# Transposed contexts laid out by numpy in place of turns on TensorE

**Profiler page.** One profiled execution on the slowest core, in us unless ns is written; L12 is line 12 of the kernel. 1 busy time (PEld: TensorE's weight loads), 2 busy tenths in 40 slices (PEclk: granted clock), 3 DMA queues, 4 the chain that ended last, 5 costly groups with the idle time before them and its releaser, 6 DMA issues. The chain is left out here.

```text
span 1754.9 us, 43816 instructions
## 1 busy us (share of the span) xinstructions
PE 1711.3 (98%) x14394; PEld 1492.7 (85%) x14394; DVE 1095.1 (62%) x2457; ACT 1055.0 (60%) x2675; POOL 764.1 (44%) x787
## 2 busy tenths in 40 slices
PE   7999999999999999999999999999999899998997
PEld 5888898888888898989898989888887688885886
DVE  5666666666666666666666666666665488884222
ACT  4667575666666666666665756566665476773221
POOL 3616252534344352526162626253433366664243
PEclk8999999999999999999999999999999999999999
DMA  4303131312212121213030303131220466664682
GB/s 148 92 13 97 31 81 34 72 49 57 58 48 64 42 73 33 76 30 83 22 90 16 96 24 85 36 74 37 68 56 8 123 185 197 194 190 137 216 324 71
DMA packets 110174, 150.56 MB, mean 86 GB/s; under 512 B 27912, under 2 KB 75788, under 8 KB 109648
## 3 DMA queue, kind: packets, MB, share of 16 engines
q1 hardware_dynamic: 103568, 135.97, 27.4%
q0 software_dynamic: 4480, 12.14, 1.8%
q10 hardware_dynamic: 1984, 0.92, 0.2%
HBM read 113.49 MB, written 37.04 MB: 86 GB/s over the span
## 5 line engine op out<-in xcount | busy, mean ns | idle before, releaser
L385 POOL TENSOR_TENSOR cs<-craw,cs 128x512 fp32r<-128x512 f32 x128 | 165.6, 1294 | 656.3 <-ACT cs L472 656.3
L677 PE MATMUL s_bank<-ct,qu 128*128 128x258 f32 x3072 | 432.4, 290 | 1.1 <-ACT prob L483 1.1
L677 PEld LDWEIGHTS s_bank<-ct,qu 128*128 128x128 f32 x3072 | 386.9, 190 | 24.9 <-issue 18.6
L483 ACT ACTIVATE prob<-s_bank,negmax 128x257 f32<-128x257 f32 x512 | 242.4, 476 | 242.5 <-DVE negmax L575 238.1
L677 PE MATMUL u_bank<-pt,cs 128*128 128x512 f32 x1536 | 379.4, 395 | 0.2 <-ACT pt L447 0.2
L677 PEld LDWEIGHTS u_bank<-pt,cs 128*128 128x128 f32 x1536 | 280.0, 188 | 58.9 <-ACT pt L447 0.5
L575 DVE TENSOR_REDUCE negmax<-s_bank 128x1 f32<-128x257 f32 x512 | 209.1, 419 | 192.4 <-PE s_bank L677 192.4
L390 POOL TENSOR_TENSOR prob<-prob,rinv 128x1024 f32<-128x1024 f32 x112 | 212.2, 1894 | 102.5 <-DVE rinv L579 100.9
L552 DVE TENSOR_TENSOR pt<-pt_bank,pt 128x512 fp32r<-128x512 f32 x256 | 172.9, 680 | 0.1
L571 DVE TENSOR_SCALAR u<-u_bank,c_last_group 128x512 f32<-128x512 f32 x128 | 96.1, 751 | 113.9 <-ACT u L466 113.8
L378 POOL TENSOR_TENSOR craw<-craw,clast 128x512 f32<-128x512 f32 x126 | 161.0, 1283 | 0.0
(11 more groups left out here) (177 smaller groups left out, 2689.4 us busy)
## 6 DMA issues: line engine op xcount, KB each, us to landing
craw<-in_ctx SPq DMA_DIRECT2D x128, 256.0 KB, 2.7
w_expert<-in_w_ffn SPq DMA_DIRECT2D x32, 768.0 KB, 6.6
clast<-in_ctx SPq DMA_DIRECT2D x128, 128.0 KB, 3.2
buf_d<-empty_rows SPq DMA_DIRECT2D x16, 642.5 KB, 6.0
rows<-buf_d SPq DMA_DIRECT2D x32, 257.0 KB, 3.5
v_d<-v_sb SPq DMA_DIRECT2D x16, 272.0 KB, 3.7
v_bd<-v_d SPq DMA_DIRECT2D x64, 68.0 KB, 2.3
x_next<-in_x SPq DMA_DIRECT2D x16, 256.0 KB, 2.7
```

Source lines behind the costliest of these rows:

```text
L385: pool.tensor_tensor(cs[:, s, 1, :, :], craw[:, b % CS, :, :], fp(cs[:, s, 0, :, :]), ALU.subtract).then_inc(c_split, 1)
L483: nc.scalar.activation(prob[:, b % 2, r, :], bank_of(("s", b, r))[:, 0:LK], ACT.Exp, bias=negmax[:, b % 2, r:r + 1], accum_out=rowsum[:, b ...
L677: mm = pe.matmul(out, w, m, start=first and i == 0, stop=last and i == len(terms) - 1)
```

**Timings so far.**

| | before |
|---|---|
| median of 3 runs | 1755.62 us (1753.06 to 1756.14) |
| profiled execution, its own time | 1756.7 us |
| its span | 1754.9 us |
| granted TensorE clock, mean | 0.993 |
| PE busy | 1711.3 us (98%) |
| PE weight loads busy | 1492.7 us (85%) |
| VectorE busy | 1095.1 us (62%) |
| ScalarE busy | 1055.0 us (60%) |
| GpSimd busy | 764.1 us (44%) |
| moved by DMA | 150.56 MB |

**Task.**

```python
x = x + xattn(layernorm(x), ctx, ctx, W_Q, W_K, W_V, W_O)   # x 128x32x256, ctx 128x257x256, 16 heads of 64
x = x + self_attention(layernorm(x))
x = x + mixture_of_experts(x)                                # 32 experts, top 1
# xattn
q = einsum('bsm,hmk->bhsk', Q, W_Q); k = einsum('bsm,hmk->bhsk', K, W_K); v = einsum('bsm,hmv->bhsv', V, W_V)
attn = softmax(einsum('bhqk,bhsk->bhqs', q, k) / sqrt(64))
heads = einsum('bhqs,bhsv->bhqv', attn, v)
out = concat(heads) @ W_O
```

**Change tried.** The host lays out each context a second time with columns in partitions (`ctx_t`, 128 x 2 x 258, the last row there twice), the last rows likewise (`c_last_t`), and the key weights already turned. The turned contexts are loaded by a DMA of their own into `traw` (two buffers) and split from there by ScalarE and VectorE. They are not lessened by the last row, so that the last row has a true score column; the rows in `cs` are lessened as before. The split of the next context moves in both engines' queues. TensorE turns neither contexts nor key weights.

```diff
@@ prepare
-            sp.dma_start(wk[:, :], ins["wk"]).then_inc(wk_in, 16)
+            sp.dma_start(wkt_raw[:, 1, :], ins["wk"]).then_inc(wk_in, 16)
+            for b in range(2):
+                sp.dma_start(traw[:, b, :, :], ins["ctx_t"][b]).then_inc(t_in[b], 16)
...
-            nc.scalar.dma_start(cx[:, :], ins["ctx"][:, LM, :]).then_inc(cx_in, 16)
+            nc.scalar.dma_start(cxt[:, :, :], ins["c_last_t"]).then_inc(late_in, 16)
...
-            for n in range(NP // PP):
-                act.wait_ge(wk_turned, n + 1)
-                nc.scalar.activation(wkt[:, 0, n * PP:(n + 1) * PP, :].rearrange("p a d -> p (a d)"), wk_ps[n][:, :], ACT.Copy).then_inc(wk_hi, 1)
+            act.wait_ge(wk_in, 16)
+            nc.scalar.activation(wkt[:, 0, :, :].rearrange("p a d -> p (a d)"), wkt_raw[:, 1, :], ACT.Copy).then_inc(wk_hi, 1)
...
@@ cross_attention
-        ct = sb("ct", [P, 2, 2, KC, LM + 2], F32R)
+        ct = sb("ct", [P, 2, 2, KC, LT], F32R)
...
@@ sync
-                            sp.wait_ge(*filled(*turned_before(g, b)))
-                            sp.sem_inc(passed_sp, 1)
                         sp.dma_start(craw[:, b % CS, :, :].rearrange("p c d -> p (c d)"),
                                      ctx_rows[bass.ds(g * GB + b, 1), 0:LM * D].rearrange("b (p n) -> (b p) n", p=P)
                                      ).then_inc(c_in[b % CS], 16)
+                        sp.wait_ge(ct_lo, g * GB + b - CT + 1)
+                        sp.sem_inc(passed_sp, 1)
+                        sp.dma_start(traw[:, b % CT, :, :].rearrange("p c k -> p (c k)"),
+                                     ctx_t_rows[bass.ds(g * GB + b, 1)].rearrange("b p n -> (b p) n")).then_inc(t_in[b % CT], 16)
@@ gpsimd
-            pool.memset(fp(ct[:, :, :, :, LM:LM + 2]), 0.0).then_inc(pad_set, 1)
-
-            pool.sem_inc(c_less, 2)
-
-            pool.wait_ge(late_in, 16 * 2)
+            subtract(0, 0)
+            subtract(0, 1)
+
+            pool.wait_ge(late_in, 16 * 3)
@@ scalar
             def ct_high(g, b):
-                high(g, ct[:, b % 2, 0, :, 0:LM], ("ct", b), ct_hi)
+                act.wait_ge(t_in[b % CT], (g * (GB // CT) + b // CT + 1) * 16)
+                act.wait_ge(*filled(*scored_before(g, b)))
+                nc.scalar.activation(ct[:, b % 2, 0, :, :], traw[:, b % CT, :, :], ACT.Copy).then_inc(ct_hi, 1)
...
+                    if b + 1 < GB:
+                        ct_high(g, b + 1)
                     exps(g, b, 0)
                     exps(g, b, 1)
                     p_high(g, b - 1)
                     c_high(g, b)
                     exps(g, b, 2)
                     exps(g, b, 3)
-                    if b + 1 < GB:
-                        ct_high(g, b + 1)
                     u_take(g, b - 1)
@@ vector
             def ct_low(g, b):
-                low(ct[:, b % 2, 1, :, 0:LM], ct[:, b % 2, 0, :, 0:LM], ("ct", b), ct_hi, g * GB + b + 1)
+                dve.wait_ge(ct_hi, g * GB + b + 1)
+                dve.tensor_tensor(ct[:, b % 2, 1, :, :], traw[:, b % CT, :, :], fp(ct[:, b % 2, 0, :, :]), ALU.subtract).then_inc(ct_lo, 1)
...
                     maxs(g, b, 1)
+                    if b + 1 < GB:
+                        ct_low(g, b + 1)
                     maxs(g, b, 2)
                     p_low(g, b - 1, 0)
                     maxs(g, b, 3)
                     p_low(g, b - 1, 1)
                     invert(g, b)
...
-                    if b + 1 < GB:
-                        ct_low(g, b + 1)
@@ tensor
-            pe.wait_ge(pad_set, 1)
...
-            def turn_c(g, b):
-                out = bank_of(("ct", b))
-                pe.wait_ge(c_less, g * GB + b + 1)
-                pe.wait_ge(*bank_free(g, ("ct", b)))
-                for d in range(KC):
-                    for c in range(KC):
-                        mm = pe.transpose(out[:, d * LM + c * P:d * LM + (c + 1) * P],
-                                          craw[:, b % CS, c, d * P:(d + 1) * P], ident[:, :])
-                mm.then_inc(fills["m"], 1)
...
                 if r == 0:
-                    pe.wait_ge(*emptied(g, ("ct", b)))
+                    pe.wait_ge(ct_lo, g * GB + b + 1)
...
                     turn_p(g, b - 1, 1)
-                    if b + 1 < GB:
-                        turn_c(g, b + 1)
                     scores(g, b, 2)
@@ order_weights (host)
+    out["wk"] = np.ascontiguousarray(arrays["wk"].reshape(NP, 2, D, DK).transpose(1, 3, 0, 2).reshape(P, NP * D))
+    rows = [KC * p + c for c in range(KC) for p in range(P)] + [LM] * (LT - LM)
+    out["ctx_t"] = np.ascontiguousarray(arrays["ctx"][:, rows, :].reshape(NB, LT, KC, P).transpose(0, 3, 2, 1))
+    out["c_last_t"] = np.ascontiguousarray(arrays["ctx"][:, LM, :].reshape(NB, KC, P).transpose(2, 1, 0))
```

More of the change, by code:

```diff
@@ L35 @@
 CS = 4
+CT = 2
+LT = LK + 1
 GT = GB * SQ
@@ L59, in keep_busy, with prepare @@
         pe.matmul(out[:, :], ident[:, :], ident[:, :].unsqueeze(1).broadcast_to([P, 4, P]), start=True, stop=True)
-def prepare(nc, ins, wq, wq_raw, wkt, wv, wo, wo_raw, cxt, xnt, craw, clast, half, eps, minus, ident, empty, c_in, l_in, late_in):
+def prepare(nc, ins, wq, wq_raw, wkt, wkt_raw, wv, wo, wo_raw, cxt, xnt, craw, clast, traw, half, eps, minus, ident, empty, c_in, l_in, t_in, late_in):
     with ExitStack() as ctx:
@@ L70, in sem @@
             return ctx.enter_context(nc.semaphore(name))
-        PP = 2
-        wk = sb("w_k", [P, KC * H * DK])
         x_in = sb("x_in", [P, KC, D])
@@ L77, in prepare @@
         rstd = sb("rstd", [P, KC, 1])
[L78 to L83, removed]
+        x_ps, unread = (ctx.enter_context(nc.psum_tensor(f"turn{i}", [P, 512], F32)) for i in range(2))
+        const_in, x_ld = sem("const_in"), sem("x_ld")
         wq_in, wk_in = sem("wq_in"), sem("wk_in")
         wq_hi = sem("wq_hi")
-        wk_turned, wk_hi = sem("wk_turned"), sem("wk_hi")
-        cx_turned = sem("cx_turned")
+        wk_hi = sem("wk_hi")
         half_set, aggregated = sem("half_set"), sem("aggregated")
@@ L91, in prepare @@
         block = ctx.enter_context(nc.Block())
-        wview = wk[:, :].rearrange("p (c h k) -> p c h k", c=KC, h=H)
         x_rows = ins["x"].rearrange("(g b) s d -> g (b s) d", g=G).rearrange("g (c p) d -> g p c d", p=P)
@@ L118, in _ @@
             pool.tensor_tensor(rstd[:, :, :], mean_var[:, :, 1:2], half[:, :, :], ALU.pow).then_inc(rstd_done, 1)
[L119 to L122, removed]
         @block.scalar
@@ L131, in _ @@
             nc.scalar.activation(xnt[:, 0], x_ps[:, :], ACT.Copy).then_inc(xnt_hi, 1)
-            for n in range(NP // PP):
-                act.wait_ge(wk_turned, n + 1)
-                nc.scalar.activation(wkt[:, 0, n * PP:(n + 1) * PP, :].rearrange("p a d -> p (a d)"), wk_ps[n][:, :], ACT.Copy).then_inc(wk_hi, 1)
-            act.wait_ge(cx_turned, 1)
-            nc.scalar.activation(cxt[:, :, :].rearrange("p c b -> p (c b)"), c_ps[:, 0:KC * NB], ACT.Copy)
+            act.wait_ge(wk_in, 16)
+            nc.scalar.activation(wkt[:, 0, :, :].rearrange("p a d -> p (a d)"), wkt_raw[:, 1, :], ACT.Copy).then_inc(wk_hi, 1)
         @block.vector
@@ L158, in _ @@
                               fp(xnt[:, 0]).rearrange("p c t -> p (c t)"), ALU.subtract)
[L159 to L162, removed]
+            dve.wait_ge(wk_hi, 1)
+            dve.tensor_tensor(wkt[:, 1, :, :].rearrange("p a d -> p (a d)"), wkt_raw[:, 1, :],
+                              fp(wkt[:, 0, :, :]).rearrange("p a d -> p (a d)"), ALU.subtract)
         @block.tensor
@@ L172, in _, with cross_attention @@
             mm.then_inc(x_turned, 1)
[L173 to L176, removed]
-                    for c in range(KC):
[L178 to L183, removed]
             keep_busy(pe, unread, ident, 2)
-def cross_attention(nc, ins, wq, wq_raw, wkt, wv, wo, wo_raw, cxt, xnt, craw, clast, half, eps, minus, ident, empty, c_in, l_in, late_in, scratch):
+def cross_attention(nc, ins, wq, wq_raw, wkt, wkt_raw, wv, wo, wo_raw, cxt, xnt, craw, clast, traw, half, eps, minus, ident, empty, c_in, l_in, t_in, late_in, scratch):
     with ExitStack() as ctx:
@@ L232, in cross_attention @@
             order["pt"] += [("pt", b - 1, c) for c in range(KC)]
-            order["m"] += [("ct", b + 1)] * (b + 1 < GB) + [("xt", 0), ("xt", 1)] * (b == LB)
+            order["m"] += [("xt", 0), ("xt", 1)] * (b == LB)
             order["u"] += [("u", b - 1, d) for d in range(KC)]
@@ L240, in cross_attention @@
         order["s"] += [("s", 0, r) for r in range(RT)]
-        order["m"] += [("ct", 0)] + [("q", p) for p in range(NP)] + [("out", 0), ("ct", 1), ("out", 1)]
-        ahead = {"ct": (0, 1), "q": range(NP), "d": range(H), "s": (0,)}
+        order["m"] += [("q", p) for p in range(NP)] + [("out", 0), ("out", 1)]
+        ahead = {"q": range(NP), "d": range(H), "s": (0,)}
         assert all(len(o) % 2 == 0 for o in order.values())
@@ L294, in cross_attention @@
         wo_split = sem("wo_split")
```

(60 more changed lines are left out.)

**Outcome.** The kernel now needs 1.3% less time.

| | before | after |
|---|---|---|
| median of 4 runs | 1755.88 us (1753.06 to 1759.43) | 1732.82 us (1729.30 to 1736.99) |
| ratio | | 0.9869 (95% interval 0.9839 to 0.9898) |
| profiled execution, its span | 1754.9 us | 1732.1 us |
| PE busy | 1711.3 us | 1671.4 us |
| moved by DMA | 150.56 MB | 184.36 MB |

The kernel is 23 us faster, where 60 us were forecast.

What follows compares the result with a forecast made beforehand. The prediction took TensorE to bound the cross attention. 56 us from the contexts' turns plus 4 us at the start made 60 us, so 1755.6 would become 1696 us, with a range of 1684 to 1712.

Steps and rivals of the forecast that it cites:

- The direction: Whole kernel: faster than 1755.6 us, at 1696 us; chance of faster 0.95, within 0.2% 0.02, slower 0.03.
- the price of the turns: Cross attention on TensorE: removing four 128x128 turns per context saves 0.44 us each context, 56 us over 128 contexts.
- The start: Kernel start: 16 key-weight turns, two of last rows and a 3.4 us memset wait go; taken as 4 us.
- The step that failed: Cross attention: what leaves TensorE leaves the path that sets the end, as long as no other engine takes its place.
- The slack that was checked: ScalarE's high parts end by 493.39; the attend reading them would load at 493.34, second half later: should just fit.
- The risk: SBUF-only split contends with GpSimd and delays exponentials freeing score banks, about 0.6 us per context: 1775 us; slower: 0.03.

**Why the prediction was wrong.**

A context's time is counted here from the start of its turns of probabilities to the next context's; a group is eight contexts and the work between, and the figures are averages over the 14 groups that follow a jump back to the loop's start.

**The direction and the price of the turns were right.** Four turns of a context were priced at 0.44 us of TensorE's time. With VectorE's copy freed of its wait, the third block of scores follows the start of the probabilities' turns after 0.87 us, against 1.30 in the kernel before: the whole price. The contexts themselves fell from 7.09 to 6.55 us, by 0.54 us, because the change took away one more wait that was not forecast. In the kernel before, TensorE waited 0.24 us at the start of most contexts for VectorE to split them (into a high and a low part); the split now comes earlier. About 0.1 us of that counted, by the difference of 0.54 and 0.44; the new place of the split was not tried alone in the kernel before. The start was right in size too: the first turns of probabilities begin at 39.77 us instead of 44.59, 4.8 us earlier, where 4 us were forecast.

**The step that failed: what leaves TensorE leaves the path, since no other engine takes its place.** It was argued from busy time: in an 80 us stretch TensorE was busy for 80.00 us, VectorE and ScalarE for about 52. But an engine with a third of its time free can still be late at one point. Between two pairs of score blocks TensorE needs a score bank that is free again, and that takes a chain of latencies: the attend's first half is ready, ScalarE copies it, VectorE waits for that and copies the other half, takes the maximum, ScalarE takes the exponential. From the first copy to the end of the exponential this is 2.51 us in both kernels. In the kernel before, the turns of probabilities and those of the context filled the time, and the bank was free 0.34 us before TensorE asked for it. The change took 0.54 us out of TensorE's own path, so 0.20 us of it became waiting, and a context fell only from 7.09 to 6.74 us. TensorE's weight loads of scores wait 40.7 us for exponentials, against 4.2 us before. **This chain is the main cause of the missing gain.** Shortening it by one wait (VectorE's copy not waiting for ScalarE's) took the changed kernel from 1732.8 to 1713.1 us, and the kernel before from 1758.2 to 1757.3, ratio 0.999 (0.9974 to 1.0006). So the wait was hidden by the turns and cost 20 us once they were gone: over half of the 37 us by which the forecast missed.

**The slack that was checked was the wrong one.** The prediction looked at ScalarE's high parts of the probabilities and the attend that reads them, and found that they just fit. In ordinary contexts they do. The slack one step earlier, between the first exponential and the third block of scores, was 0.34 us, less than the 0.44 us taken out, and was named only under the risks.

**The risk was half right.** The prediction priced a conflict of VectorE's SBUF-only subtraction with GpSimd's long operations at 0.6 us per context and 1775 us. The conflict exists and is larger: with the split put back where it was before the change, beside GpSimd's scaling, the subtraction took 2.18 us in place of 0.69 and the kernel 1877.8 us. The change keeps clear of it, since it moved the subtraction between the maxima, where its median is 0.69 us. The Trainium skill, page "SBUF — State Buffer", section "SBUF: two separate sides", says that a VectorE operation with two SBUF inputs and a GpSimd operation that reads SBUF share a pair of ports as an exclusive lock, which the one that starts first holds for its whole instruction. This case's traces agree: the 2.18 us operation started 0.26 us after GpSimd's 1.89 us one and ended 0.55 us after it, somewhat less than its own 0.69 us, and the same subtraction from PSUM took 0.69 us beside it.

**The rest of the gap.** The first context of each group grew from 7.22 to 7.72 us where 6.78 was due, which is 0.9 us in each of the 14 passes behind a jump back to the loop's start, some 13 us. In the loop's first pass and in the group behind the loop the same context takes 6.50 and 6.56 us, so the loss goes with the jump back. ScalarE enters its loop body late there and has the split's 0.63 us to fit in before either the exponentials or the probabilities' high parts. In the kernel with the wait removed, moving it behind two exponentials of that context did not help (1719.4 us against 1713.1): the attend waited instead. In the changed kernel, leaving out the loads of turned contexts after the first two cut that context to 7.22 us, so half of this is the loads' doing; over the cross attention of the profiled executions that is 7.2 us, but by 1729.95 us against 1732.82 the timed runs do not tell it from nothing. How the loads reach ScalarE, and why it then stands some 0.9 us and waits for nothing that is shown, with the loads or without, stays open.

Between groups two turned contexts left and 0.44 us came, not 0.88: the turns of probabilities now wait 0.41 us at the start and the third block of scores 0.60 us in place of 0.19. These parts add up for a group: 0.9 us in the first context, 0.9 us in contexts 2 to 6, 0.4 us between groups, of 3.5 us due and 1.3 us come. Removing the wait on ScalarE's copy gave back 1.3 us of the group, 1.0 in contexts 2 to 6 and 0.2 behind them, and nothing in the first. Over the whole stretch from the first turns of probabilities to the last, 56 us were due and 22.5 us came (1301.8 to 1279.2 us); with VectorE's copy freed of its wait the same stretch took 1259.5 us, 19.7 us less, and this and the first contexts' 13 us are nearly all of the difference. The part behind that stretch, which the change does not touch, took 413.1 us in this profile and 408.5 in the one before. With such code unchanged it took 408.3 to 419.4 us in the other profiles, so these 4.5 us are not laid to the change.

**What to carry to other kernels.**

When an engine is busy all the time, taking work from it pays only up to the next latency that this work covered. Before pricing the removal, take each wait of that engine that stands right behind the removed work and ask when its releaser ends: how long before the engine asks for it is all that the removal can win there (0.34 us here, of 0.54 us taken out), however idle the releaser's engine is on average. When an operand moves from PSUM to SBUF, look at which GpSimd operation runs beside the VectorE operation that reads it.

**What the runs showed that was not expected.**

- VectorE's 128x516 subtraction with both inputs in SBUF took 2.18 us beside GpSimd's 1.89 us scaling, and 0.69 us away from it; with one input in PSUM it (128x512) took 0.69 us beside the same scaling.
- A wait that costs 20 us in one kernel costs nothing that the timed runs show in its parent, though VectorE stands in it there too: 113.8 us in 112 waits, against 199.7 us in 128.
- In the changed kernel ScalarE stood 0.79 to 1.13 us in the first context of each group behind a jump back to the loop's start, with no wait that the profile shows. Without the loads of turned contexts the stall stays, and that context is 0.50 us shorter. In the loop's first pass and in the group behind the loop it is not there.
- The split of a context held TensorE up too: its weight loads waited 0.24 us for VectorE's subtraction in most contexts of the kernel before, 18.6 us in 76 waits that the profile names "issue".
